# Attention steps in one round instead of two, with small score units first

**Profile.** How to read it: one execution, slowest core, us unless ns; L and a number is a source line. 1 busy time by engine, 2 the same in 40 slices (tenths; PEclk the granted TensorE clock), 3 DMA queues, 4 the chain that set the end, 5 groups by cost and what they waited for, 6 DMA issues and landing times. The chain is left out here.

```text
span 2604.4 us, 57172 instructions
## 1 busy us (share of the span) xinstructions
PE 2528.3 (97%) x22246; PEld 2155.7 (83%) x22246; DVE 1725.7 (66%) x4485; ACT 1368.4 (53%) x2451; POOL 699.0 (27%) x488
## 2 busy tenths in 40 slices
PE   7999799999999999999999999999799999999998
PEld 5788688888888888888888888888688888888887
DVE  7888777777777777777877777777531722723613
ACT  2100266666666666666666666666343444434432
POOL 5666634224314414404413422400110000010000
PEclk9999999999999999999999999999899999999999
DMA  5667612212202212211221221221443544445434
GB/s 175 200 207 232 216 32 86 89 34 88 86 32 90 85 42 80 86 68 62 76 73 58 89 86 34 88 103 34 136 170 144 203 158 175 169 160 199 143 145 147
DMA packets 145281, 298.40 MB, mean 115 GB/s; under 512 B 22132, under 2 KB 65268, under 8 KB 137080
## 3 DMA queue, kind: packets, MB, share of 16 engines
q1 hardware_dynamic: 132440, 277.14, 30.7%
q10 hardware_dynamic: 12576, 17.58, 2.4%
HBM read 198.17 MB, written 96.47 MB: 113 GB/s over the span
## 5 line engine op out<-in xcount | busy, mean ns | idle before, releaser
L828 ACT ACTIVATE long_pt<-ps_ring 128x512 f32<-128x512 f32 (+1 forms) x448 | 243.1, 574 | 457.0 <-PE ps_ring L979 456.1
L888 DVE CUSTOM_DVE_ANT_0 long_rows<-ps_ring,bias,row_min 128x512 f32<-128x512 f32 (+2 forms) x640 | 398.3, 667 | 84.4 <-PE ps_ring L968 84.4
L979 PE MATMUL ps_ring<-ident,long_rows 128*128 128x128 f32 x3200 | 413.3, 278 | 6.4 <-ACT long_rows L819 6.1
L819 ACT ACTIVATE long_rows<-long_rows,row_min 128x1152 f32<-128x1152 f32 (+7 forms) x256 | 415.6, 1636 | 3.1 <-DVE row_min L888 3.1
L1012 PE MATMUL ps_v<-long_pt,v 128*64 128x128 f32 x6400 | 405.7, 277 | 0.0
L1012 PEld LDWEIGHTS ps_v<-long_pt,v 128*64 128x64 f32 x6400 | 344.1, 137 | 72.1 <-issue 63.3
L979 PEld LDWEIGHTS ps_ring<-ident,long_rows 128*128 128x128 f32 x3200 | 344.1, 140 | 59.2 <-issue 56.8
L918 DVE COPY long_pt<-ps_ring 128x512 f32<-128x512 f32 (+1 forms) x448 | 258.0, 600 | 86.4 <-PE ps_ring L979 83.6
L792 POOL CAST piece_hi<-piece 128x512 fp32r<-128x512 f32 x48 | 30.4, 633 | 943.1 <-DVE lo_max L924 485.9
L968 PE MATMUL ps_ring<-high 64*128 64x512 f32 (+2 forms) x1280 | 260.0, 401 | 18.0 <-DVE low L871 11.8
L888 DVE CUSTOM_DVE_ANT_0 long_rows<-ps_ring,bias 128x512 f32<-128x512 f32 x256 | 166.7, 689 | 144.7 <-PE ps_ring L968 144.7
(11 more groups left out here) (128 smaller groups left out, 4832.2 us busy)
## 6 DMA issues: line engine op xcount, KB each, us to landing
high<-slab_scratch SPq DMA_DIRECT2D x200, 512.0 KB, 4.4
low<-qk_scratch SPq DMA_DIRECT2D x32, 1024.0 KB, 7.3
qk_scratch<-turned_qk SPq DMA_DIRECT2D x256, 64.0 KB, 2.1
qk_scratch<-turned_qk ACTq DMA_DIRECT2D x256, 64.0 KB, 2.3
v_scratch<-v_rows SPq DMA_DIRECT2D x16, 1024.0 KB, 4.4
v<-v_scratch SPq DMA_DIRECT2D x16, 1024.0 KB, 6.3
attn_scratch<-o_turned SPq DMA_DIRECT2D x256, 64.0 KB, 1.6
piece<-in_slabs SPq DMA_DIRECT2D x48, 256.0 KB, 3.8
```

The costliest lines, as they stand in the source:

```text
L819: act.activation(r, r, ACT.Exp, bias=row_min[:, t, head, last:last + 1], scale=-1.0, accum_out=row_sum[:, kind, head:head + 1]).then_inc(e ...
L828: act.activation(pt[kind][:, head, k0:k0 + k, :], ps[:, bank(e), 0:k * P].rearrange("p (k c) -> p k c", k=k), ACT.Copy).then_inc(out_by_ac ...
L888: dve.tensor_tensor_reduce(rows_of(step, kind)[:, head, k0:k0 + w], ps[:, bank(("s", unit, head)), 0:w], bias[:, of_pair(step) % 2, head, ...
L979: last = pe.transpose(ps[:, bank(e), j * P:(j + 1) * P], rows_of(step, kind)[:, head, (k0 + j) * P:(k0 + j + 1) * P], ident[:])
```

**Old kernel.**

- median of 3 runs: 2608.5 us (2605.16 to 2609.96)
- profiled execution: 2606.21 us, span 2604.4 us
- mean granted TensorE clock: 0.993
- TensorE busy: 2528.3 us, 97% of the span
- VectorE busy: 1725.7 us, 66%
- ScalarE busy: 1368.4 us, 53%
- 1000 to 1100 us (attention): TensorE, VectorE, ScalarE busy: 99.14, 78.91, 68.11 us
- copy of the inverse row sums (L901), 128 times: 293/295/1877 ns (least, median, most)

**Computes.**

```python
qkv = jnp.einsum('bsd,dhf->bshf', x, w_qkv) + b_qkv
q, k, v = jnp.split(qkv, 3, axis=-1)
q = q * cos + _rotate_half(q) * sin
k = k * cos + _rotate_half(k) * sin
...
scores = jnp.einsum('bhqd,bhkd->bhqk', q, k) / jnp.sqrt(jnp.float32(f))
scores = scores + alibi[None]
scores = jnp.where(causal == 0, -1000000000.0, scores)
weights = jax.nn.softmax(scores, axis=-1)
attn = jnp.einsum('bhqk,bhkd->bhqd', weights, v).transpose(0, 2, 1, 3)
return jnp.einsum('bshd,hdm->bsm', attn, w_out) + b_out
...
x = _layernorm(x + attention(x))
x = _layernorm(x + feed_forward(x))
```

**Patch.** All scores of a step, all weighing and all transposes now run in one round. The score units of a row of odd width begin with the small one, and the kind whose first unit is smaller goes first, so the first unit of a step is small where it can be. VectorE copies out transposed groups 1, 3, 5 and 7 of a step's ten, ScalarE the other six and the inverse. The spread of the inverse row sums moves from VectorE to ScalarE, after its copy of group 4. VectorE adds all ten biases of the next step, then inverts, normalises, copies its four groups, and in three steps of eight reduces a piece. ScalarE takes all exponentials of a step before its copies.

```diff
--- before.py
+++ after.py
@@ -57,25 +57,26 @@
 
 def score_units(t):
 
-    units = [(k0, min(BANK, width(t) - k0)) for k0 in range(0, width(t), BANK)]
-    if len(units) > 1 and units[-1][1] == P:
-
-        k0 = units[-2][0]
-        units[-2:] = [(k0, 3 * P), (k0 + 3 * P, 2 * P)]
-    return units
-
-
-
-ROUNDS = 2
+    over = width(t) % BANK
+    if over == P and width(t) > P:
+
+        cuts = [0, 2 * P, 5 * P]
+    else:
+        cuts = [0, over] if over else [0]
+    cuts += range(cuts[-1] + BANK, width(t) + 1, BANK)
+    return [(a, b - a) for a, b in zip(cuts, cuts[1:])]
+
+
 STEP_UNITS = 5
-CUT_UNITS = CUT_GROUPS = 2
-
-
-def round_units(step, r):
-
-    units = [(kind, c) for kind in range(2) for c in range(len(score_units(query_tile(step, kind))))]
+
+
+def step_units(step):
+
+
+    kinds = sorted(range(2), key=lambda kind: score_units(query_tile(step, kind))[0][1])
+    units = [(kind, c) for kind in kinds for c in range(len(score_units(query_tile(step, kind))))]
     assert len(units) == STEP_UNITS
-    return [(kind, c, STEP_UNITS * step + i) for i, (kind, c) in enumerate(units) if (i >= CUT_UNITS) == (r == 1)]
+    return [(kind, c, STEP_UNITS * step + i) for i, (kind, c) in enumerate(units)]
 
 
 def turn_groups(t):
@@ -83,38 +84,36 @@
     return [(k, min(4, t + 1 - k)) for k in range(0, t + 1, 4)]
 
 
-def round_groups(step, r):
-
-    groups = [(step, kind, h, g) for kind in range(2) for h in range(2)
-              for g in range(len(turn_groups(query_tile(step, kind))))]
-    return [e for e in groups if (e[1] == 1 or e[3] >= CUT_GROUPS) == (r == 1)]
+def step_groups(step):
+
+    return [(step, kind, h, g) for kind in range(2) for h in range(2)
+            for g in range(len(turn_groups(query_tile(step, kind))))]
 
 
 
 
 ENTRIES = []
 for _s in range(-1, ALL_STEPS):
-    for _r in range(ROUNDS):
-        if _s + 1 < ALL_STEPS:
-            ENTRIES += [("s", u, h) for _, _, u in round_units(_s + 1, _r) for h in range(2)]
-        if _s >= 0:
-            ENTRIES += round_groups(_s, _r)
-            if _r == ROUNDS - 1:
-                ENTRIES.append(("i", _s))
+    if _s + 1 < ALL_STEPS:
+        ENTRIES += [("s", u, h) for _, _, u in step_units(_s + 1) for h in range(2)]
+    if _s >= 0:
+        ENTRIES += step_groups(_s)
+        ENTRIES.append(("i", _s))
 PLACE = {e: i for i, e in enumerate(ENTRIES)}
 
 TURNS = [e for e in ENTRIES if e[0] != "s"]
 TURN_PLACE = {e: i for i, e in enumerate(TURNS)}
 
 
+
+DVE_GROUPS = (1, 3, 5, 7)
+
+
 def by_act(e):
 
     if e[0] == "i":
         return True
-    step, kind, h, g = e
-    if kind == 0 and g < CUT_GROUPS:
-        return h == 1
-    return round_groups(step, 1).index(e) not in (1, 3)
+    return step_groups(e[0]).index(e) not in DVE_GROUPS
 
 
 ACT_SUM = list(itertools.accumulate((by_act(e) for e in TURNS), initial=0))
@@ -811,23 +810,32 @@
                 if steps(step - 1):
 
                     act.wait_ge(inverted, step)
-                units = STEP_UNITS * step + (STEP_UNITS if kind else len(score_units(t)))
                 last = len(score_units(t)) - 1
                 for head in range(2):
-                    act.wait_ge(biased, 2 * units - 1 + head)
+                    act.wait_ge(biased, 2 * STEP_UNITS * (step + 1) - 1 + head)
                     r = rows_of(step, kind)[:, head, 0:width(t)]
                     act.activation(r, r, ACT.Exp, bias=row_min[:, t, head, last:last + 1], scale=-1.0,
                                    accum_out=row_sum[:, kind, head:head + 1]).then_inc(exped, 1)
 
-            def evacuate(step, r):
-                for e in round_groups(step, r):
-                    if by_act(e):
-                        _, kind, head, g = e
-                        k0, k = turn_groups(query_tile(step, kind))[g]
-                        act.wait_ge(turned, TURN_PLACE[e] + 1)
-                        act.activation(pt[kind][:, head, k0:k0 + k, :],
-                                       ps[:, bank(e), 0:k * P].rearrange("p (k c) -> p k c", k=k),
-                                       ACT.Copy).then_inc(out_by_act, 1)
+            def evacuate(step, i):
+
+                e = step_groups(step)[i]
+                if by_act(e):
+                    _, kind, head, g = e
+                    k0, k = turn_groups(query_tile(step, kind))[g]
+                    act.wait_ge(turned, TURN_PLACE[e] + 1)
+                    act.activation(pt[kind][:, head, k0:k0 + k, :],
+                                   ps[:, bank(e), 0:k * P].rearrange("p (k c) -> p k c", k=k),
+                                   ACT.Copy).then_inc(out_by_act, 1)
+
+            def spread(step):
+
+                act.wait_ge(inverted, step + 1)
+                if steps(step - 1):
+                    act.wait_ge(turned, TURN_PLACE["i", step - 1] + 1)
+                act.activation(inv_rows[:].rearrange("p k (h d) -> p k h d", h=2),
+                               row_inv[:].rearrange("p k (h a) -> p k h a", a=1).to_broadcast([P, 2, 2, DH]),
+                               ACT.Copy).then_inc(inv_spread, 1)
 
             def copy_inverse(step):
                 e = ("i", step)
@@ -848,9 +856,11 @@
                     act.activation(bias[:, 0, 1, at], rel[:, at], ACT.Copy, scale=slopes[:, 1:2]).then_inc(first_bias, 1)
             for step in range(ALL_STEPS):
                 exp(step, 0)
-                evacuate(step, 0)
                 exp(step, 1)
-                evacuate(step, 1)
+                for i in range(len(step_groups(step))):
+                    evacuate(step, i)
+                    if i == 4:
+                        spread(step)
                 copy_inverse(step)
 
         @block.vector
@@ -874,8 +884,8 @@
                 dve.tensor_tensor(bias[:, 0, 1, own], bias[:, 0, 1, own], mask[:], ALU.add).then_inc(first_ready, 1)
                 dve.wait_ge(first_ready, 3)
 
-            def add_bias(step, r):
-                for kind, c, unit in round_units(step, r):
+            def add_bias(step):
+                for kind, c, unit in step_units(step):
                     t = query_tile(step, kind)
                     k0, w = score_units(t)[c]
                     off = S - width(t) + k0
@@ -892,15 +902,11 @@
                             row_min[:, t, head, c:c + 1]).then_inc(biased, 1)
 
             def invert(step):
-
                 dve.wait_ge(exped, exps(step, 1, 1))
+                if steps(step - 1):
+
+                    dve.wait_ge(inv_spread, step)
                 dve.reciprocal(row_inv[:], row_sum[:]).then_inc(inverted, 1)
-                if steps(step - 1):
-                    dve.wait_ge(turned, TURN_PLACE["i", step - 1] + 1)
-                dve.wait_ge(inverted, step + 1)
-                dve.tensor_copy(inv_rows[:].rearrange("p k (h d) -> p k h d", h=2),
-                                row_inv[:].rearrange("p k (h a) -> p k h a", a=1).to_broadcast([P, 2, 2, DH])) \
-                    .then_inc(inv_spread, 1)
 
             def norm(step):
                 dve.wait_ge(pv_done, step + 1)
@@ -909,9 +915,8 @@
                     dve.wait_ge(stored[step % 2], step // 2 * 32)
                 dve.tensor_tensor(o_turned[:, step % 2, :, :], ps_v[:], inv_wide[:], ALU.mult).then_inc(normed, 1)
 
-            def evacuate(step, r, i):
-
-                e = [e for e in round_groups(step, r) if not by_act(e)][i]
+            def evacuate(step, i):
+                e = step_groups(step)[i]
                 _, kind, head, g = e
                 k0, k = turn_groups(query_tile(step, kind))[g]
                 dve.wait_ge(turned, TURN_PLACE[e] + 1)
@@ -927,27 +932,22 @@
             first_pair()
             for step in range(-1, ALL_STEPS + 1):
                 if steps(step + 1):
-                    add_bias(step + 1, 0)
-                if steps(step):
-                    evacuate(step, 0, 0)
-                    evacuate(step, 0, 1)
-                    if step % STEPS in PIECE_STEP:
-                        reduce_piece(of_pair(step), PIECE_STEP.index(step % STEPS))
-                if steps(step + 1):
-                    add_bias(step + 1, 1)
+                    add_bias(step + 1)
                 if steps(step):
                     invert(step)
                 if steps(step - 1):
                     norm(step - 1)
                 if steps(step):
-                    evacuate(step, 1, 0)
-                    evacuate(step, 1, 1)
+                    for i in DVE_GROUPS:
+                        evacuate(step, i)
+                    if step % STEPS in PIECE_STEP:
+                        reduce_piece(of_pair(step), PIECE_STEP.index(step % STEPS))
 
         @block.tensor
         def _(pe):
-            def score(step, r):
+            def score(step):
                 n, m = of_pair(step), of_pair(step) % 2
-                for kind, c, unit in round_units(step, r):
+                for kind, c, unit in step_units(step):
                     t = query_tile(step, kind)
```

(42 more changed lines are left out.)

**After the run.** The kernel after takes 2520.23 us (median of 4 runs, 2518.72 to 2522.37), the kernel before 2607.76 us beside it.

The account below looks back on a forecast made before the run. The prediction took TensorE to set the time in the attention steps. From 2608.5 us it took off 46 for hand-offs removed and added 6 for ring pressure, giving 2568 us, range 2545 to 2600.

Parts of the forecast that it names:

- The mechanism: On TensorE in attention: three of six hand-offs between kinds of work go, 0.36 us a step, 46 us over 128 steps.
- the slow first pair of scores: Transposes to scores on TensorE: first pair of score matmuls holds the engine 0.34 us, the next 0.24, so 0.10 us.
- It waits for other engines almost nowhere: TensorE in the attention steps: largest wait, on copies out of the ring, 3.6 us over 1,200 us.
- Moving a small copy is worth nothing in itself: VectorE and ScalarE have slack, so moving a small copy from one to the other gains nothing.
- The ring: Ten score banks wanted in a ring of seven: fits with little to spare, small unit first; 0.05 us a step, 6 us.
- strongest way to the other side: Ring wait every step, ScalarE's inverse copy or VectorE's first banks 0.6 us late: costs 77 us, about 2640; slower 0.16.

**Why the prediction had the side right and the size wrong.**

**The main cause.** The gain of 87.5 us is mostly, about 62 us, the price that TensorE pays each time it changes between scores, weighing and transposes. The kernel before makes six such changes in each of 128 steps, the kernel after three. Two more changes a step, with all else as it was, cost 37.7 us when put between weighing and transposes (2557.96 us against 2520.23 for the kernel after) and 43.5 us when put between scores and weighing (2563.76 us). The rest, about 25 us, are waits that the two-round order had and that one round has not: for a wide exponential and for the inverse row sums.

**The mechanism was named and its size was short.** The prediction took 0.36 us a step for three changes of kind, 46 us in all. The starts of the matmuls give 0.135 us for scores to weighing, 0.157 for weighing to transposes and 0.193 for transposes to scores, 0.485 us or 62 us. It had the gap of 0.08 to 0.09 us at each and the slow first pair of scores (0.10 us). It missed that the first matmuls of weighing and of the transposes are slow as well, by 0.050 and 0.057 us. This term was 16 us too small, the first step that failed. The Trainium skill, "TensorEngine Tiling (Array Packing)", Key Properties, states that changing the tiling mode, not just the tile, drains TensorE. The three kinds are of three shapes here (64\*128, 128\*64 and 128\*128 in the profile), and the trace agrees: 0.085 to 0.100 us at every change of shape and none between heads, units or groups of one shape. The feed-forward stage of the same trace separates the shape from the operation, as its products and its transposes are both 128\*128. The kernel after there:
```profile
1964.11 0.28 PE L1446 MATMUL ps_acc<-high,hb_hi 128*128 128x256 f32 x1
1964.23 0.28 PE L1448 MATMUL ps_acc<-high,low 128*128 128x256 f32 x1
1964.35 1.03 PE L1460 MATMUL ps_acc<-ident_f,y_nat 128*128 128x128 f32 x8
1965.14 0.36 PE L1443 MATMUL ps_acc<-high,hb_hi 128*128 128x256 f32 x1
1965.34 0.28 PE L1446 MATMUL ps_acc<-high,hb_hi 128*128 128x256 f32 x1
```
The transposes follow the product by its own pitch of 0.12 us, and 0.99 us pass from their start to the second product behind them, which is 8 x 0.109 + 0.12. So the change from product to transposes and back costs nothing that can be seen (under 0.01 us), and the price in the attention stage goes with the shape. This holds for products and transposes; no trace here has scores and weighing in one shape.

**"It waits for other engines almost nowhere" was the second step that failed.** It rested on the profile's view of waits, whose largest entry was 3.6 us in 1,200; all four entries were 9.7 us, and the prediction put none of them into its sum. That view counts only the time after a matmul's modelled end, so a gap of 0.46 us in the starts stands in it as 0.29 us, and one of 0.18 us not at all. By the starts, TensorE lost 27.4 us in the stage beside its changes of kind (gaps inside the scores left out), and 2.8 us after. Two runs on the kernel before confirm this: with the first 512 columns of the long exponential left out in the four widest of eight steps it took 2597.26 us, 13.2 us less; with the inverse row sums spread by ScalarE, 2601.05 us, 7.8 us less. The two are not fully additive: in each the other wait grew by 2 to 4 us. The prediction counted nothing for these 25 us. Why one round is free of the wait for the exponential can be read from the order. The two exponentials of a long tile take 2.0 us each in the widest step and are needed by its transposes. Before, only half of the scores and of the weighing lay ahead of these, and the second head was wanted 0.3 us before its exponential had ended. Now all scores and all weighing lie ahead, 1411.50 - 1404.47 = 7.0 us in a step of the kernel after.

**"Moving a small copy is worth nothing in itself"** was wrong for the kernel before (7.8 us) and right for the kernel after: with this copy put back on VectorE it took 2522.25 us, 2.0 us more and within its noise.

**The ring was judged rightly.** The prediction said that ten score banks in a ring of seven fit with little to spare if the small unit goes first, and allowed 6 us. None of these show: the trace after names no wait of TensorE for a bank between 330 and 1700 us. One reading under it was off: the 0.67 us that it took for the bias on a bank of 512 columns is the mean of a group of several widths, and 512 alone took 0.69 or 0.75 us. With the large units first the kernel took 2596.18 us, 76 us more: VectorE then reads the third bank late for the fifth unit of scores, 0.45 us in the step looked at and 0.6 us on average (76 / 128). So the order of the units carries no gain of its own, but without it the single round would have given back seven eighths of what it brings. This is the wait that the prediction named as its strongest way to the other side (VectorE's first banks 0.6 us late, 77 us); it comes only with the large units first.

**The sum.** Predicted: 46 - 6 = 40 us. Measured: 62 from the changes of kind and 25 from the waits, 87 of 87.5. With the hand-offs alone at their right size and the waits left out the forecast would have been 2552 us, inside its range and still 32 us off.

**What to carry to other kernels.**

On a full TensorE count how often it changes between matmuls of different shape: a change cost 0.14 to 0.19 us here, so put the work of one kind together, as far as the buffers between allow. A ring smaller than a round (seven banks for ten scores) worked here with its first entries small, since what counted was when VectorE had read the first three. Read lost time from the starts of the matmuls; a busy share of 99% and a list of waits of about 10 us left most of 27 us of waits and twice 62 us of changes unseen.

**What the runs showed of the hardware.**

- Semaphore waits inside one kind cost nothing when they are met: transposes follow each other by 0.109 us across the groups, and units of scores by their pitch. In the attention stage only changes of kind cost, and there each is a change of shape; from products to transposes of one shape, in the feed-forward stage, nothing was lost.
- The slower first matmuls behind a change, 0.05 to 0.10 us, were a third to a half of its price. They had not been expected for weighing and transposes.
- A copy of 128x256 from SBUF to SBUF on VectorE took 0.293 us at the least and 1.877 at the most. Of the 37 copies in the kernel before that took over 0.4 us, 26 ended 0.15 us after a GpSimd product (TENSOR_TENSOR) that had started before them. The Trainium skill, "SBUF — State Buffer", "SBUF: two separate sides", says that the port pair that VectorE and GpSimd share is an exclusive lock: whichever of a GpSimd operation and a VectorE operation in a 2-port mode or with two SBUF inputs starts first holds it for the whole instruction, and the other fully blocks. The trace agrees for these 26. It does not agree for GpSimd's bias instruction of some 2.8 us: 5 copies took 0.29 to 0.30 us wholly inside one, and the other 11 slow copies ended 1.6 us before it did. ScalarE took a steady 0.41 us for the same copy.
